# Experts: dense over all tokens, or 15 gathered tiles of 128 places with resident weights

### What does this kernel compute?

```python
logits = x2 @ router_w                          # (512, 8)
probs = jax.nn.softmax(logits, axis=-1)
top_p, top_e = jax.lax.top_k(probs, 2)
...
for e in range(E):                              # E = 8
    h = h + jnp.where(m, jax.nn.gelu(xd @ w_in[e] + b_in[e]), 0.0)      # 512 -> 512
...
for e in range(E):
    y = y + jnp.where(m, h @ w_out[e] + b_out[e], 0.0)                  # 512 -> 512
y = y * sp[:, None]
out = jnp.zeros((T, Dm), x.dtype).at[st].add(y)
```

### What does the change do?

The experts are computed by tiles of 128 places. Tile j < 8 takes the first 128 tokens of expert j; 7 more tiles take what is beyond 128, 256 or 384 tokens of an expert, and which expert a tile has is found at run time and loaded into a register. TensorE ranks the tokens of each expert with a triangular 0/1 matrix, VectorE makes from the ranks a 0/1 matrix `pick`, and TensorE gathers the tile's tokens, already transposed, with matmuls against it; the same matrix gives each place its gate and its token number. Each tile then has 48 up matmuls of 128 columns and 12 down matmuls of 512 columns. A GpSimd DMA with row numbers adds the tile's 128 rows to a buffer in DRAM, one such DMA at a time, and at the end that buffer is copied to the output. Layer norm, router, softmax and choice stay. All 8 experts' weight halves stay in SBUF; 10 of the 16 weight matrices are loaded during self-attention and 7 high and 5 low halves made at its end; for that, cross-attention's key buffers and several of self-attention's are laid into one big store, and attention's Wo is loaded later.

```diff
 # self_attention, block.sync
+                sp.wait_ge(y_ready, QT)
+                sp.dma_start(keep.w_o, a["attn_WoT"]...).then_inc(loaded["Wo"], 16)
                 for n, (w, m, _) in enumerate(TILES):
...
+                sp.wait_ge(v_ready, QT)
+                for u in range(UNITS_EARLY):                 # 10
+                    load_expert_unit(nc, a, keep, u)
 # self_attention, block.scalar, behind the last head
+                for u in range(LOWS_EARLY + UNITS_AHEAD):    # 7
+                    expert_unit_high(nc, act, keep, u)
 # self_attention, block.vector, around the last residual sum
+                for u in range(LOWS_EARLY - QT + 1):
+                    expert_unit_low(nc, dve, keep, u)
                 for t in range(QT):
                     dve.wait_ge(z_ready, t + 1)
                     nc.vector.tensor_tensor(x[:, t, :], x[:, t, :], bank[4 + t][:], ALU.add).then_inc(x2_ready, 1)
+                    if t < QT - 1:
+                        expert_unit_low(nc, dve, keep, LOWS_EARLY - QT + 1 + t)
 # experts, block.gpsimd
+                pool.wait_ge(x_stored, 16)
+                for j in range(TILES):                       # 15
+                    pool.wait_ge(to_set, j + 1)
+                    pool.wait_ge(y_out, j + 1)
+                    if j >= 1:
+                        pool.wait_ge(scattered, 16 * j)
+                    nc.gpsimd.indirect_dma_start(total[:, :], bass.IndirectOffsetOnAxis(ap=to[:, j:j + 1], axis=0),
+                                                 y[:, j % 3, :], None, compute_op=ALU.add).then_inc(scattered, 16)
 # experts, block.sync
+                sp.wait_ge(scattered, 16 * TILES)
+                sp.dma_start(out[0], total[0:T]).then_inc(stored, 16)
 # experts, block.tensor
+                def expert_of(j):
+                    if j < E:
+                        return slice(j, j + 1)
...
+                    return bass.ds(pe.value_load(of_tile_int[0:1, j - E:j - E + 1], min_val=0, max_val=E - 1), 1)
+                def dispatch(j, e):
+                    pe.wait_ge(picked, j + 1)
...
+                    for z in range(2):
+                        if j >= 1:
+                            pe.wait_ge(xd_out[z], j)
+                        for d in range(DT):
+                            for t in range(QT):
+                                i = nc.tensor.matmul(XD[z][:, d * P:(d + 1) * P], rows[:, z, t, d * P:(d + 1) * P],
+                                                     pick[:, j % 2, t, :], start=(t == 0), stop=(t == QT - 1))
+                        i.then_inc(xd_ready, 1)
...
+                def project_up(j, e):
...
+                    for m in range(HT):
...
+                        for k in range(DT):
+                            for w, z in PARTS:
+                                left = W[:, e, 0, w, k, m * P:(m + 1) * P].rearrange("p e n -> p (e n)")
+                                i = nc.tensor.matmul(UP[m // 2][:, m % 2 * P:(m % 2 + 1) * P], left, xd[:, z, k, :], ...)
+                def project_down(j, e):
...
+                    for k in range(HT):
+                        for z, w in PARTS:
+                            right = W[:, e, 1, w, k, :].rearrange("p e n -> p (e n)")
+                            i = nc.tensor.matmul(DOWN[:], hh[:, z, k, :], right, ...)
+                e = expert_of(0)
+                dispatch(0, e)
+                turn_gates()
+                for j in range(TILES):
+                    e_next = expert_of(j + 1) if j + 1 < TILES else None
+                    project_up(j, e)
+                    if j + 1 < TILES:
+                        dispatch(j + 1, e_next)
+                    project_down(j, e)
...
 # experts, block.scalar, per tile: 4 gelus of 128 columns, 2 high halves of 256, then
+                    if j + 1 < TILES:
+                        xd_low(j + 1)
+                    act.wait_ge(weight_set, j + 1)
+                    act.wait_ge(down_ready, j + 1)
+                    if j >= 3:
+                        act.wait_ge(scattered, 16 * (j - 2))
+                    nc.scalar.activation(y[:, j % 3, :], DOWN[:], ACT.Copy, scale=weight[:, j:j + 1]).then_inc(y_out, 1)
+                    for u in highs_of(j):
+                        expert_unit_high(nc, act, keep, u)
 # experts, block.vector, before the tiles and per tile
+                pick_tile(0)
+                pick_tile(1)
+                xd_high(0)
+                information(0)
+                overflow()                                   # 18 small operations on counts and ranks
+                for j in range(TILES):
...                                                           # two low halves of the hidden values
+                    if j + 1 < TILES:
+                        xd_high(j + 1)
+                        information(j + 1)
+                    pick_tile(j + 2)
+                    lows(j)                                  # 2 units for j < 5
```

More of the change, by code:

```diff
@@ L69 @@
 H_SCALE = 16.0
+TOP = 2
+OVER = TOP * T // P - 1
+TILES = E + OVER
+GATE_SCALE = 16384.0
+UNITS = 2 * E
+UNIT = DT * H
+UNITS_AHEAD = 2
+UNITS_EARLY = 10
+LOWS_EARLY = 5
 def one_of(n):
@@ L802, in _ @@
                     sp.dma_start(t[:], a[n]).then_inc(masks_loaded, 16)
+                sp.wait_ge(y_ready, QT)
+                sp.dma_start(keep.w_o, a["attn_WoT"].rearrange("(k p) n -> p k n", p=P)).then_inc(loaded["Wo"], 16)
                 for n, (w, m, _) in enumerate(TILES):
@@ L1109, in experts @@
         ident = keep.ident
[L1110 to L1117, removed]
+        x = keep.x
+        W = keep.slots[:, 0:UNITS * UNIT].bitcast(F16).rearrange("p (e n z k m) -> p e n z k m", e=E, n=2, z=2, k=DT)
+        xn, xT = sb("xn", [P, QT, D]), sb("xT_e", [P, DT, T])
+        rows = sb("rows", [P, 2, QT, D], F16)
+        pick = sb("pick", [P, 2, QT, P], F16)
+        xd = sb("xd", [P, 2, DT, P], F16)
+        hT = sb("hT", [P, HT, P])
+        hh = sb("hT_halves", [P, 2, HT, P], F16)
+        y = sb("y", [P, 3, D])
         b_in = sb("b_in", [P, E * HT])
@@ L1120, in experts @@
         router = sb("router", [P, DT, E])
+        before, ones = sb("before", [P, P], F16), sb("ones", [P, P], F16)
+        places = sb("places", [P, OVER * P], F16)
+        token = sb("token", [P, QT, E, 4], F16)
+        unused = sb("unused", [P, 2])
+        tiles = sb("tiles", [1, OVER, E])
         logits, probs = sb("logits", [P, QT, E]), sb("probs", [P, QT, E])
         top, left, gate = sb("top", [P, QT, 8]), sb("left", [P, QT, E]), sb("gate", [P, QT, E])
+        sel = sb("sel", [P, QT, E], F16)
+        rank = sb("rank", [P, QT, E])
+        more = sb("more", [P, E])
+        steps = sb("steps", [P, 4, 4 + E])
+        over = sb("over", [P, 2, QT, E])
+        over_at = sb("over_at", [P, 3, QT])
+        chosen = sb("chosen", [1, OVER, E])
+        of_tile = sb("of_tile", [1, 2, OVER])
+        of_tile_int = sb("of_tile_int", [1, OVER], mybir.dt.int32)
+        info = sb("info", [P, TILES, 4])
+        weight = sb("weight", [P, TILES])
+        back = sb("back", [P, TILES])
+        to = sb("to", [P, TILES], mybir.dt.uint32)
         lmax, lneg, lsum, lrec = (sb(n, [P, QT]) for n in ("lmax", "lneg", "lsum", "lrec"))
@@ L1126, in experts @@
         rs = sb("rs_e", [P, 7, QT])
[L1127 to L1131, removed]
+        total = nc.dram_tensor("expert_sums", (T + P, D), F32).ap()
+        bank = [ctx.enter_context(nc.psum_tensor(f"e_bank{i}", [P, 512], F32)) for i in range(8)]
@@ new lines, in experts, with lows_of, highs_of @@
+        info_out, back_set = sem("info_out"), sem("back_set")
+        x_stored, scattered, stored = sem("x_stored"), sem("scattered"), keep.stored
+        LOWS_AT = {-1: 1}
+        LOWS_AT.update({j: 2 for j in range((UNITS - LOWS_EARLY - 1) // 2)})
+        def lows_of(j):
+            first = LOWS_EARLY + sum(n for i, n in LOWS_AT.items() if i < j)
+            return range(first, first + LOWS_AT.get(j, 0))
+        def highs_of(j):
+            return [u + UNITS_AHEAD for u in lows_of(j) if u + UNITS_AHEAD < UNITS]
@@ L1155, in _ @@
                     sp.dma_start(t[:], s).then_inc(small_loaded, 16)
[L1156 to L1162, removed]
-                sp.wait_ge(stored, 16)
+                for u in range(UNITS_EARLY, UNITS):
+                    load_expert_unit(nc, a, keep, u)
@@ L1175, in _, with add @@
                     for k in range(DT):
-                        i = nc.tensor.matmul(down[0][:, t * E:(t + 1) * E], xT[:, k, t * P:(t + 1) * P], router[:, k, :],
+                        i = nc.tensor.matmul(SMALL[0][:, t * E:(t + 1) * E], xT[:, k, t * P:(t + 1) * P], router[:, k, :],
                                              start=(k == 0), stop=(k == DT - 1))
                 i.then_inc(lg_ready, 1)
-                PARTS = ((0, 0), (0, 1), (1, 0))
-                def up_one(e, b, first=False):
-                    pe.wait_ge(w_split[0], e + 1)
+                def add(out, left, right, start, stop):
```

(195 more changed lines are left out.)

252 lines of the change are left out of this document (169 added, 83 removed).

### What did one profiled run look like?

The page is one execution under the profiler, slowest core; times in us unless marked ns, Lnnn a source line. Parts: engine busy times, 40 slices in busy tenths (PEclk is TensorE's granted clock), DMA queues, the critical chain, the costliest instruction groups (busy, mean ns, idle before and its releaser), DMA issues. The chain is left out here.

```text
span 2005.5 us, 54057 instructions
## 1 busy us (share of the span) xinstructions
PE 1881.4 (94%) x23292; PEld 1292.1 (64%) x23292; DVE 1228.6 (61%) x1804; ACT 1313.4 (65%) x1605; POOL 1167.2 (58%) x577
## 2 busy tenths in 40 slices
PE   6879999999999999999999999999999979678998
PEld 3347777777777777777777777777767643444443
DVE  6986667666766666676667666766521146656543
ACT  5647776777777777767776777777788706645441
POOL 4537777777777777776776777677789810120000
PEclk9999999999999999999999999999999989887999
DMA  7300000000000000000000000000022000005210
GB/s 228 103 5 2 6 6 2 6 6 2 2 6 6 2 2 6 6 2 2 6 6 2 2 6 2 2 2 2 2 67 100 2 2 22 1 1 179 95 63 22
DMA packets 32742, 49.46 MB, mean 25 GB/s; under 512 B 2808, under 2 KB 18808, under 8 KB 32512
## 3 DMA queue, kind: packets, MB, share of 16 engines
q1 hardware_dynamic: 32512, 46.06, 7.1%
HBM read 43.96 MB, written 1.05 MB: 22 GB/s over the span
## 5 line engine op out<-in xcount | busy, mean ns | idle before, releaser
L312 POOL TENSOR_TENSOR pl<-p,ph 128x1024 f16<-128x1024 f32 x512 | 1084.2, 2139 | 405.9 <-ACT ph L556 405.8
L628 DVE TENSOR_REDUCE cmx<-slot 128x2 f32<-128x1024 f32 x512 | 623.7, 1224 | 254.5 <-PE slot L360 254.2
L549 ACT ACTIVATE p<-slot 128x1024 f32<-128x1024 f32 x512 | 496.5, 1021 | 251.2 <-PE slot L376 251.2
L556 ACT ACTIVATE ph<-p 128x1024 f16<-128x1024 f32 x512 | 510.9, 1049 | 0.0
L401 PE MATMUL pv<-vt,ph 128*128 128x129 f16 x3072 | 387.7, 221 | 6.4 <-POOL pl L312 3.5
L403 PE MATMUL pv<-vt,pl 128*128 128x65 f16 x3072 | 371.0, 193 | 0.0
L401 PEld LDWEIGHTS pv<-vt,ph 128*128 128x128 f16 x3072 | 277.1, 97 | 112.1 <-issue 88.8
L349 PE MATMUL slot<-w_hl,store 128*128 128x128 f16 x4608 | 299.0, 219 | 0.3 <-ACT p L549 0.3
L349 PEld LDWEIGHTS slot<-w_hl,store 128*128 128x128 f16 x4608 | 276.3, 98 | 5.7 <-ACT p L549 0.7
L403 PEld LDWEIGHTS pv<-vt,pl 128*128 128x128 f16 x3072 | 279.0, 98 | 0.0
L337 PE MATMUL slot<-store,w_hl 128*128 128x256 f16 x1980 | 251.9, 272 | 0.3
(11 more groups left out here) (189 smaller groups left out, 2125.2 us busy)
## 6 DMA issues: line engine op xcount, KB each, us to landing
store<-in_ctxT SPq DMA_DIRECT2D x32, 384.0 KB, 3.7
store<-in_L_ffn_w_in SPq DMA_DIRECT2D x8, 1024.0 KB, 7.5
store<-in_L_ffn_w_out SPq DMA_DIRECT2D x8, 1024.0 KB, 5.5
store<-in_L_xattn_Wo SPq DMA_DIRECT2D x1, 2048.0 KB, 10.1
w_raw<-in_wk_pairs SPq DMA_DIRECT2D x8, 192.0 KB, 2.4
w_raw<-in_wv_pairs SPq DMA_DIRECT2D x8, 192.0 KB, 2.4
p<-in_x SPq DMA_DIRECT2D x4, 256.0 KB, 3.3
store<-in_x SPq DMA_DIRECT2D x1, 1024.0 KB, 5.7
```

Source lines behind the costliest of these rows:

```text
L312: nc.gpsimd.tensor_tensor(PL[:, k % P_RING], p32[:, k % P32_RING], ph[:, k % P_RING], ALU.subtract).then_inc(pl_ready, 1)
L549: nc.scalar.activation(p32[:, k % P32_RING], W[:].rearrange("p h n -> p (h n)"), ACT.Exp, scale=EXP_SCALE).then_inc(exp_done, 1)
L556: nc.scalar.activation(ph[:, k % P_RING], p32[:, k % P32_RING], ACT.Copy).then_inc(ph_ready, 1)
L628: nc.vector.tensor_reduce(cmx[:, p % 2, :, 2 * (b % 2) + unit % 2, b // 2], W[:], X_AXIS, ALU.max).then_inc(m_red, 1)
```

### How fast was the old version?

| what | value |
|---|---|
| time, median of 3 runs (lowest to highest) | 2008.43 us (2005.73 to 2009.98) |
| profiled execution, time / span | 2007.3 us / 2005.5 us |
| mean granted TensorE clock, of full speed | 0.981 |
| TensorE matmul busy, whole span | 1881.4 us (94%) |
| DVE / ACT / POOL busy, whole span | 1228.6 / 1313.4 / 1167.2 us |
| self-attention's out projection (L953): matmuls | 32, 14.0 us |
| expert stage, first instruction to end of span | 1805.5 to 2005.5 us |
| TensorE in the expert stage: up (L1189) and down (L1213) | 89.7 + 84.0 us |
| granted clock and PE busy, 1810 to 1830 us | 0.67, 16.80 of 20 us |
| granted clock and PE busy, 1850 to 1990 us | 1.00, 140 of 140 us |
| weights of the experts: loads | 16 of 1024 KB, 7.5 and 5.5 us to landing (median) |

### What was predicted before the run?

The prediction took TensorE to bound the expert stage: 55 us removed, with start, weight splitting, first tile, registers and end given back, -55 + 15 + 6.5 + 5 + 10 + 7 = -11.5 us, about 1996 us, range 1976 to 2030 us.

### Faster or slower?

The kernel now needs 1.5% less time.

| | before | after |
|---|---|---|
| time, median (lowest to highest) | 2008.25 us (2005.73 to 2009.98, 4 runs) | 1977.66 us (1975.87 to 1979.92, 4 runs) |
| ratio to before, 95% interval | 1 | 0.9849 (0.9832 to 0.9866) |
| span of the profiled execution | 2005.5 us | 1975.8 us |
| mean granted TensorE clock | 0.981 | 0.978 |

The kernel is 30.6 us faster; 1996 us (1976 to 2030) was forecast. The direction was right and the time lies in the range, near its lower end; the gain was about 2.5 times what was forecast.

What follows compares the result with a forecast made beforehand.

Steps and rivals of the forecast that it cites:

- the price of a tile: Expert stage: 80 matmuls of 128 columns at 0.065 us, 12 of 512 at 0.219; about 7.9 us per tile, 119 us for all.
- The stretch of before: Expert stage before the change: 768 matmuls of 512 columns, busy 89.7 + 84.0 = 173.7 us, waiting 0.5 us.
- Experts in a register: Seven tiles with the expert in a register: loading it and computing addresses, 1.5 us each, +10 us.
- Weight splitting in tiles 1 to 4: ScalarE makes two weight halves ahead of the next gelu, so TensorE waits about 1.6 us per tile: +6.5 us.
- First tile at a low clock: First matmuls of the expert stage run slower after more idle time; the first tile loses some 5 us.
- Start and end: Before up: ranking, picking, gathering, evicting and last halves, +15 us; after the tiles: accumulating DMA and DRAM copy, +7 us.
- The rival: Accumulating DMAs one at a time, over 10 us each, set the end: about 2030 us; chance of slower 0.27.

### Why was the prediction wrong in size?

**Main cause of the outcome.** TensorE set the end before and sets it after, and the change takes work from it: 768 matmuls of 512 columns became 15 tiles of 80 matmuls of 128 columns and 12 of 512. From the first up matmul to the last down the kernel took 178.7 us before and takes 127.3 us after: -51.4 us. Gathering adds 32 matmuls of 128 columns to each tile, but a tile of 128 places needs 7.16 us in all where nothing waits, and 15 of them are 107 us. About 6 us of the 51.4 us are clock and not work: before, two up projections took 13.3 us in place of 10.4 and the bias 5.9 in place of 3.8, while after only one down was slow, by 1.8 us. That the work of a tile counts in full was shown by leaving out the last seven tiles, which take 54.9 us in the trace: the time fell by 53.8 us, to 1923.85 us. Given back are 15.5 us before the first up matmul (3.0 before the stage, 12.5 in it) and 6.3 us at the end: 51.4 - 15.5 - 6.3 = 29.6 us, the difference of the two spans.

**The step that failed: the price of a tile.** The prediction took 0.065 us for a matmul of 128 columns and 7.9 us for a tile. It had divided the busy time of cross-attention's 4608 such matmuls, 299.0 us, by their count. But these matmuls come in groups of 18, one of which reads 1.17 us in the trace of before:

```profile
500.60 1.17 PE L349 MATMUL slot<-w_hl,store 128*128 128x128 f16 x18
```

One matmul lasts 0.219 us from its start to its end, and only the last one's end counts: (1.17 - 0.219) / 17 = 0.056 us from start to start. The quotient 1.17 / 18 = 0.065 has the run-out of each group in it. In the tiles the next matmul follows at once: 32 in 1.79 us and 48 in 2.68 us, 0.056 us each. That is 0.74 us less per tile, 11 us over 15 tiles, the largest error of the sum. The Trainium skill, TensorE: Matmul & The Clock Gate, section Back-to-back issue gap, gives about 56 ns for the gap of isolated matmuls of 128 columns, with which the trace agrees (0.0559 us); the same section gives about 81 ns for a stream where each matmul has a weight load, and here each has one too, so with that figure the trace does not agree, and the measurement decides.

**The stretch of before was undercounted.** The prediction took the busy time of the up and down matmuls, 173.7 us. From the first up to the last down there are also the gates' transposes, a wait for them and the bias matmuls, 7.1 us, while 2 us of the busy times overlap: 178.7 us. That is 5.0 us more gain; the bias matmuls after (3.8 us, in tiles 0 and 1), likewise not counted, take most of it back.

**Experts in a register: mis-sized.** The prediction priced loading the expert's number and computing addresses at 1.5 us for each of seven tiles, 10 us; no row had such a load, and the 1.5 us had no source. Five tiles take 0.8 to 0.9 us and one 0.2 us more than 7.16 us, and up of the last tile 0.1 us more, 4.6 us in all. With fixed addresses the time fell by 4.8 us, to 1972.84 us, and up of these seven tiles took 2.68 or 2.69 us each.

**Weight splitting in tiles 1 to 4: right mechanism, too small.** The prediction had TensorE wait 1.6 us in each of these tiles. ScalarE does make its two high halves ahead of the next gelu, and TensorE waits for it: 1.4, 1.5, 3.5 and 2.3 us, 8.7 us in all. Down of tile 3 then takes 4.4 instead of 2.6 us, at a lower clock, which the prediction did not have. Together 10.5 us, not 6.5. Without the splitting in the tiles the time fell by 11.3 us, to 1966.31 us. In tiles 1 and 2 the bias matmuls, 1.9 us each, run during ScalarE's work and hide part of it; tile 3, without them, shows the whole. In tile 4 the two high halves follow each other in 3.7 us without a wait for VectorE, and TensorE waits 2.3 us.

**First tile at a low clock: absent in this run.** 5 us were set down for it. The 32 gathers before it do run at 3.59/32 = 0.112 us, but up of tile 0 takes 2.84 us, near its 2.68. In three of the four profiled runs of the kernels with a part left out it took 4.2 to 4.4 us, so the term is worth 0.2 to 1.7 us.

**Start and end: right as sums.** +15 us was estimated for the start, 15.5 us came: ranks, picks, gather and its copies follow the router, and the last halves and the stage's entry cost 3.0 us ahead of it. The parts were each off and cancel, which is luck: about 2 us were set down for the last halves, and 3.0 came; about 4.3 us because the first up now has to come behind the gates, and 5.3 came; about 9 us from the gates to the first up, and 7.2 came. +7 us was estimated for the end, 6.3 us came; the last accumulating DMA, 5.5 us up to the copy behind it, is most of that.

**The rival was priced right and didn't happen.** The rival was that the accumulating DMAs, one at a time, set the end. One takes mostly 5.5 us to the next, once 6.9 us (6 was held likelier, over 10 would have set the end), less than the shortest tile of 7.16 us; only the first takes longer, 9.4 us. With 14 of 15 left out the time was 1979.18 us, no different from 1977.66 within the intervals.

Added up, in the stretch of the tiles, 119 + 6.5 + 5 + 10 = 140.5 us forecast against 127.3 measured: -11 (tile) - 5.4 (register) - 5 (clock) + 4.0 (splitting) + 3.8 (bias) = -13.6 us, of 13.2 us to be explained; with the 5.0 us missed on the side of before these are the 18 us between the forecast sum (-11.5 us) and the spans (-29.7 us).

That weights are resident and loaded early is not itself a gain on the path: before, TensorE stood idle 0.5 us ahead of its up and down matmuls (173.7 us busy), so that much at most could be saved there. Whether the shorter tiles would be fed in time without the early loads and halves was not tried.

### What carries over to other kernels?

When a kernel is bound by one engine, count what the change takes from that engine in its own stretch, from first to last instruction, with the clock that it had there, and price each piece by the distance from one start to the next, not by busy time over count, which has the run-out of every short group in it. A serial helper (here one DMA at a time) costs nothing as long as its own pitch is below the length of the step that it serves; here 5.5 us, at most 6.9 us, against 7.2 us. Work put on a helper engine between a result and the next gelu costs in each step just what the main engine doesn't cover at that place, so look where the cover differs from step to step.

### What did the runs show of the hardware?

- TensorE's clock in the same code differs from run to run once the engine has waited. Granted clock in two stretches of the changed kernel and two of the kernel with one accumulating DMA (columns: stretch, its length, busy time and number of instructions of PE, PEld, DVE, ACT and POOL, then the granted clock, DMA share, GB/s):

```profile
1869.00:1873.00 4.00, 0.77 (x17) 0.68 (x14) 0.69 (x2) 3.94 (x8) 1.35 (x1) 1.00 0.54 63
1873.00:1878.00 5.00, 4.74 (x21) 2.07 (x22) 4.93 (x12) 0.41 (x2) 1.54 (x1) 0.66 0.34 35
```

```profile
1875.00:1880.00 5.00, 4.82 (x12) 1.79 (x13) 4.93 (x12) 0.10 (x1) 0.00 (x0) 0.50 0.01 3
...
1887.00:1892.00 5.00, 4.67 (x20) 2.03 (x21) 4.93 (x12) 0.39 (x2) 0.00 (x0) 0.66 0.01 2
```

After the wait of 3.5 us in tile 3, in which the granted clock still reads 1.00, the 12 matmuls of down took 4.43 us in one run and 5.28 us in the other, at 5.28/12 = 0.44 us each, which is the lower level (1.2 GHz) all through, twice the 0.2175 us of 2.61/12. After the shorter wait in tile 4 they took 2.75 us in one and 4.44 us in the other. In the last tile, after a wait of 1.8 us, they took 2.78 us and 4.46 us. The waits thus cost up to 2.7 us more than their own length.
- With the expert in a register, 48 matmuls take 3.4 to 3.5 us (0.073 us each) in tiles 9 to 13, and 2.79 us in tile 8, which follows a tile with fixed addresses, and in tile 14, ahead of whose up no further register is loaded. With fixed addresses they take 2.68 us. Which of the two it needs, the load of the next register or addresses from one, stays open.
- The first accumulating DMA with row numbers took 9.4 us to the next, of the next five, four took 5.4 to 5.7 us and one 6.9 us, 1.54 us of it busy on GpSimd.
